# A wait on POOL for the third of four gathers, once per step, in a graph-network kernel

**Trace summary.** The page is one execution under the profiler, slowest core; times in us unless marked ns, Lnnn a source line. Parts: engine busy times, 40 slices in busy tenths (PEclk is TensorE's granted clock), DMA queues, the critical chain, the costliest instruction groups (busy, mean ns, idle before and its releaser), DMA issues.

```text
span 2082.7 us, 32537 instructions
## 1 busy us (share of the span) xinstructions
PE 1532.4 (74%) x6531; PEld 1196.6 (57%) x6532; DVE 779.1 (37%) x1635; ACT 390.0 (19%) x720; POOL 1343.3 (64%) x2098
## 2 busy tenths in 40 slices
PE   0056457577778678678677998887776999987888
PEld 0033235455657466556555776665665787866676
DVE  8566336355212124334352122343443222222232
ACT  0000011121101022212222112222222122322223
POOL 4867847678775855486685765547567656667660
PEclk9966567677878799888788998998988999999899
DMA  7845645456675645454555774435445655555550
GB/s 267 318 121 141 181 113 146 137 149 180 193 210 157 194 138 140 123 168 134 146 165 150 229 215 135 128 109 157 133 138 161 201 174 175 158 148 169 155 153 16
DMA packets 132285, 334.45 MB, mean 161 GB/s; under 512 B 18527, under 2 KB 63228, under 8 KB 130534
## 3 DMA queue, kind: packets, MB, share of 16 engines
q0 software_dynamic: 81984, 267.98, 45.3%
q10 hardware_dynamic: 46248, 48.38, 7.5%
q1 hardware_dynamic: 3936, 16.62, 2.1%
HBM read 313.70 MB, written 19.20 MB: 160 GB/s over the span
## 4 chain that ended last, share of the span: by engine, by line
PE 51%; issue 16%; DVEq 13%; another core or an unknown queue 9%; DVE 7%; POOL 2%; ACT 1%; DMA 1%; POOLq 0%; ACTq 0%; SPq 0%
PE ps_blk L516 19%; PE ps_agg L455 11%; PE ps_win L443 7%; PE ps_y L524 4%; PE ps_blk L498 3%; PE ps_blk L503 3%; DVEq L872 3%; DVEq L862 2%; DVE hot_key L877 2%; DVEq L867 2%; PE ps_win L430 2%; DVEq L886 1%; POOL rows L367 1%; PE ps_tr L430 1%
## 5 line engine op out<-in xcount | busy, mean ns | idle before, releaser
L382 POOL DMA_INDIRECT rows<-x_parts,idx x1008 | 1022.2, 1014 | 641.1 <-PE ps_agg L455 472.8
L516 PE MATMUL ps_blk<-cell,wih_sb 128*128 128x250 f32 x2400 | 546.0, 384 | 18.6 <-issue 14.0
L516 PEld LDWEIGHTS ps_blk<-cell,wih_sb 128*128 128x128 f32 x2400 | 458.8, 194 | 92.0 <-issue 27.2
L455 PE MATMUL ps_agg<-rows,onehot 128*125 x1204 | 364.4, 460 | 132.9 <-DVE onehot L886 104.4
L455 PEld LDWEIGHTS ps_agg<-rows,onehot 128*125 128x125 f32 x1204 | 255.7, 217 | 210.6 <-issue 151.8
L886 DVE SCALAR_TENSOR_TENSOR onehot<-iota_f,tile_first,dst_u 128x500 f32 x301 | 223.2, 743 | 338.9 <-remote 136.0
L352 POOL COPY idx<-src_sb 128x1 int32 x1044 | 272.2, 261 | 15.4 <-issue 8.8
L643 ACT ACTIVATE cell<-ps_blk,bg_sb 128x250 f32<-128x250 f32 x300 | 139.1, 470 | 720.8 <-remote 331.5
L430 PE MATMUL ps_tr<-hot_key,hot_lo 128*128 x344 | 80.7, 357 | 175.3 <-issue 100.6
L443 PE MATMUL ps_win<-adj,hot_key 128*128 128x250 f32 x588 | 166.1, 425 | 48.8 <-issue 43.1
L443 PEld LDWEIGHTS ps_win<-adj,hot_key 128*128 128x128 f32 x588 | 124.4, 214 | 88.0 <-issue 68.7
(11 more groups left out here) (120 smaller groups left out, 805.0 us busy)
## 6 DMA issues: line engine op xcount, KB each, us to landing
hot_key<-in_xb ACTq DMA_DIRECT2D x21, 896.0 KB
rows<-x_parts,idx POOLq DMA_INDIRECT x1008
x_t<-in_xT ACTq DMA_DIRECT2D x25, 250.0 KB
x_n<-in_x ACTq DMA_DIRECT2D x25, 250.0 KB
out<-y ACTq DMA_DIRECT2D x25, 250.0 KB
x_parts<-wih_sb SPq DMA_DIRECT2D x4, 1024.0 KB, 6.8
wih_sb<-in_x ACTq DMA_DIRECT2D x6, 512.0 KB, 8.1
x_parts<-cell SPq DMA_DIRECT2D x2, 1024.0 KB, 7.1
```

The source lines that it names most:

```text
L382: g.indirect_dma_start(rows_f[:, k * QC + j, :], None, x_parts, bass.IndirectOffsetOnAxis(ap=idx[:, k, j:j + 1], axis=0)).then_inc(landed[ ...
L455: ins = mm(o, onehot[:, hot * QC + j, 0:TN], rows[:, ds(slot + j, 1), :].squeeze(1), start=(first and j == 0), stop=False)
L516: last = mm(o, wih_sb[:, k, col:col + P], h_t[:, k, :], start=(k == 0), stop=(k == KH - 1))
```

**Old kernel.**

| what | value |
|---|---|
| time, median of 3 runs | 2085.57 us (2079.5 to 2108.84) |
| the profiled execution's own time | 2084.67 us |
| its span | 2082.7 us |
| TensorE matmul busy | 1532.4 us (74%) |
| POOL busy | 1343.3 us (64%) |
| VectorE busy | 779.1 us (37%) |
| ScalarE busy | 390.0 us (19%) |
| queue of the gathers, share of the 16 DMA engines' span | 45.3% |
| HBM traffic over the span | 160 GB/s |
| mean granted TensorE clock, share of full speed | 0.853 |
| TensorE's share of the chain that ended last | 51% |

**Task.**

```python
agg = jax.ops.segment_sum(x[src], dst, num_segments=N)      # N = 6250, 200000 edges
h = jax.nn.relu(agg @ W_rel + b_rel + x @ W_root)           # 256 -> 512
gates = h @ W_ih.T + b_ih + b_hh                            # 512 -> 4 x 512
i, f, g, o = jnp.split(gates, 4, axis=-1)
c = jax.nn.sigmoid(i) * jnp.tanh(g)
h_lstm = jax.nn.sigmoid(o) * jnp.tanh(c)
out = layernorm(x + h_lstm @ W_fc + b_fc)
```

**Change tried.** At the end of each step of the main gather loop POOL waits on the semaphore of the step's third gather (QC is 4, so the index is 2). The semaphore rises by 16 when a gather has landed; the loop's first round is r = 1, so the value waited for is the one that belongs to this step's gather. The first seven steps, which are gathered before the loop, are as they were.

```diff
                             rows_f[:, k * QC + j, :], None, x_parts,
                             bass.IndirectOffsetOnAxis(ap=idx[:, k, j:j + 1], axis=0)).then_inc(landed[k][j], 16)
                         copy_index(chunk, k + IDX_AHEAD, j)
+                    pool.wait_ge(landed[k][QC - 2], r * 16 + 16)
             for k in range(RING):
                 for j in range(QC):
                     pool.wait_ge(landed[k][j], ((steps + (RING - 1)) // RING) * 16)
```

**Effect.** Slower: a run takes 4.2% more time than it did.

The changed kernel took 2171.4 us (median of 10 runs, 2165.5 to 2174.3), the kernel before 2095.1 us in the same comparison (10 runs, 2063.8 to 2111.0): a ratio of 1.042, 95% interval [1.038, 1.047]. The change makes the kernel slower by 4.2%, outside the predicted range of 2078 to 2122 us.

A forecast was written before the change was run, and what follows sets the result against it. The prediction took TensorE's order of matmuls as the bound, with POOL's added wait covered by idle time; 2085.6 us plus 5 us for dense stretches where the ring of gathered steps runs low gave 2091 us, range 2078 to 2122 us.

The forecast's parts named there:

- SyncE counts a step 2.6 us after its fourth gather ended, so the third lands 2.6 us after its own end: Main gather loop: fourth gather started at 122.34 us, took 0.97 us, counted landed at 125.9 us; third assumed equally delayed.
- The wait costs 0.8 to 1.0 us per step: End of each POOL step: POOL arrives 1.8 us after the third gather's end, its landing comes at 2.6 us.
- POOL has 472.8 us of idle time, so 200 to 250 us more on it are covered: POOL's waits for aggregation matmuls to free a slot were to absorb the added waits of 252 steps.
- TensorE's own order of matmuls sets the end, at one step per 7.6 us: Whole kernel: TensorE demands a step per 7.6 us; POOL, at 6.5 to 6.7 us with the wait, stays faster.
- The strongest way to the other side: Gathers land 1.3 us later under load, POOL's step takes 7.9 us and bounds: 2157 us; slower by over 2%: 0.13.

**Why the prediction was wrong.**

I forecast no change, 2091 us; the kernel became 4.2% slower. The main cause of the measured time is that POOL's step, with the wait, became the kernel's bound: landed steps went from one in 7.60 us to one in 8.01 us, and TensorE, which had waited 3.3 us for landed steps before, now waits 343 us for them. Moving the wait shows it. With the wait on the fourth gather in place of the third, POOL's median step was 9.05 us and the kernel took 2502.7 us; with the wait on the third, 7.64 us and 2171.4 us; with a wait for POOL's own last index copy, which drains its queue and waits for no landing, 6.65 us and 1903.2 us. Each microsecond on the step costs some 235 to 270 us, about the number of steps.

**"SyncE counts a step 2.6 us after its fourth gather ended, so the third lands 2.6 us after its own end": right.** In the changed kernel the median from a gather's start to its landing is 3.6 us (over the 36 gathers whose landing the trace tells), of which 0.97 us is the instruction. The Trainium skill, page "DMA: Bandwidth & Descriptors", section "Anatomy of one DMA — SWDGE (gpsimd) path", gives a fixed cost of about 2.0 us per transfer, and 436 GB/s for the bytes; the estimate from it for 256 KB is 2.6 us. The trace agrees with that if one counts from the end of the instruction, and takes 1 us more from its start.

**"The wait costs 0.8 to 1.0 us per step": the step that failed first.** The median step grew by 1.77 us, from 5.87 to 7.64 us. I counted the time until the landing (0.8 us; for gathers that follow each other at 1.33 us the sum gives 0.9, not my 1.0) and left out what comes behind it. Without a wait POOL's sequencer passes the head of the next step while earlier gathers run, and the gathers still follow each other at 1.33 us. A wait at the end of the step stops it, and about 1.0 us passes after the release (1022.00 to 1022.98 us in the trace) before the next gather starts. The drain that waits for no landing shows most of it by itself: the gap between the steps went from 0.36 to 1.22 us. The sum is 0.8 + 1.0 = 1.8 us. The mean grew by more than the median, since some landings are later (up to 7.0 us from the start): less POOL's waits for TensorE it was 7.60 - 1.88 = 5.72 us per step before and is 8.01 - 0.17 = 7.84 us now, so the wait costs 2.1 us per step.

**"POOL has 472.8 us of idle time, so 200 to 250 us more on it are covered": this fell with the size.** 2.1 us times 252 steps are some 530 us, more than all of the idle time. Nor can all of it be used: it lay in 52 waits of up to 21.3 us, not in every step, and 42 us of it are left. The waits changed sides: POOL for TensorE from 472.8 to 41.7 us, TensorE for landed steps to 343.0 us.

**"TensorE's own order of matmuls sets the end, at one step per 7.6 us": wrong, and more so than the size.** 7.6 us was not the demand of the computation. At POOL's pace of before, TensorE, VectorE and ScalarE stood still at times for nothing that the profile shows: 795 us of such waits, nearly all of ScalarE and VectorE, and 254 us of TensorE's idle time put down to "issue", where 94 us are left when POOL is slowed by a drain. I call these stretches hold-ups. With six small copies per step spread between the gathers, which make a median step of 6.64 us with no wait added, these waits were gone and the kernel took 1903.1 us against 2096.1 us on the same chip. So the page of the kernel before gave away that something was amiss: 9% of the chain under "another core or an unknown queue", on a kernel of one core, and 13% under VectorE's queue. I read past both. Had the wait cost what I forecast, a step of 6.5 to 6.7 us, the kernel would not have stayed at 2091 us: three kernels with a median step of 6.64 to 6.69 us took 1901 to 1903 us, and the wait on the second gather (6.31 us) 1926.7 us.

So the change does two things. It takes the hold-ups away: slowing POOL to a median of 6.65 us brought 2096 to 2178 us, depending on the chip, down to 1903 us. And it slows POOL past what the kernel can bear. On one chip, the kernel before took 2096.1 us, the one with the spread copies 1903.1 us and the changed one 2162.2 us: 193 us less and then 259 us more. Such a split adds up by itself; what supports it is that the changed kernel's trace on this chip has 2.6 us of unexplained waits, and that its median step is 0.93 us longer than with the copies, some 234 us over 252 steps. On a chip on which the kernel before takes 2178 us the same times would give no loss at all; the changed kernel was not run on it.

**The hold-ups themselves** come when POOL issues gathers fast over several steps, whatever its mean over the kernel, which is one step in 7.60 us with them and one in 6.92 us without. Halving the bytes of each gather left them at 806 us, and spreading the same added work evenly took them away as well as one break per step did. What in the chip holds the engines up is not settled. It is not TensorE's or VectorE's data: a matmul stood 5.4 us behind its neighbour though the tile it waited for was ready 8 us before, and register operations of 32 to 40 ns took up to 0.71 us on the sequencers of both engines. The Trainium skill, page "Runtime: NRT & Kernel Launch", section "Instruction fetch mechanics", says that each sequencer fetches its program in 16 KB blocks through a DMA queue of its own. The trace agrees on the size (63 packets, 1.03 MB), but does not point there for the cause: the first instruction queue moved 63 blocks before and 64 with the drain, and in the stretch from 995 to 1010 us, which has a hold-up of 5 us, no block was moved. The Trainium skill, page "SBUF — State Buffer", section "Terms", says that VectorE and GpSimd share a port pair and block each other, and that TensorE has ports of its own. No run tests that pair, but it can't be all: TensorE's register operations were stretched like VectorE's.

The strongest way to the other side that I gave, a gather that lands 1.3 us later under load and so a step of 7.9 us and 2157 us, came near in time and in step length. That is luck: the landing was not later, and the missing microsecond lay in the restart.

**What to carry to other kernels.**

A wait at the end of an engine's loop costs the time to its release and the restart of the queue behind it, here about 1 us, because the head of the next round no longer hides behind running instructions. An engine off the critical path can be too fast, as POOL was here: read the "remote" and "unknown queue" shares of a one-core profile before taking the present pace for the demand, and try a small slowdown of a busy gather queue, here six copies that add 0.8 us to a step, before tuning anything else. Where a change moves a bound, measure the time at two or three settings of the same knob; one setting alone hid a gain of 193 us behind a loss of 259 us.

**What was not expected of the hardware.**

- With POOL at a median of 5.87 us per four gathers the other engines are held up, at 6.64 to 6.69 us they are not: 2096.1 us against 1903.1 us on one chip, 2177.8 us against 1901.2 us on another. At 6.31 us there are 208 us of unexplained waits left, and 1926.7 us.
- The kernels that are free of the hold-ups repeat within some 0.4% (1899.0 to 1905.3 us with the spread copies, 2165.5 to 2174.3 us for the change), the kernel before ranges over 2% on one chip (2071.1 to 2111.7 us) and differs by 4% between two chips (2096.1 and 2177.8 us).
- During a hold-up VectorE's sequencer moves in jumps of 0.7 us, each with a few operations of 0.00 to 0.02 us in it, and TensorE's sequencer makes such jumps too (698 and 700 ns at 1002.5 and 1004.6 us). SyncE's loop branch took up to 703 ns. POOL's own sequencer makes no such jumps: its register operation at L377 took 42 to 43 ns, 216 times over.
